# Two attentions and two routed expert layers in one launch: a folded entry, wider routing products and an earlier norm

### What does this kernel compute?

```python
h = tok(x)                                            # 4096 rows of an embedding, columns scaled
h = h + attn0(layernorm(h))                           # 12 heads of 16, rope, causal
t = layernorm(h)                                      # first experts: 8, top 2, gelu gate
h = h + (layernorm(t + moe0(t)) * gamma + beta)
h = h + attn1(layernorm(h))                           # 12 heads of 64, not causal
h = h + moe1(layernorm(h))                            # 8 experts, top 2, logits = t @ router_w.T
```

### What was edited?

Four things are altered. In the first attention the scaling, moments and norm of a sequence are booked eight steps earlier, and the norm of the very first sequence goes to VectorE. In the second attention the entry's norm, scale, shift and sum become two fused passes for each tile on VectorE and an addition of `beta` to `z` on GpSimd; the preparation with its two barriers is spread into the engines' own lists; and the first sequence's norm is again on VectorE, its root ahead of the next gathers. In the routing the counting product of 8 tiles becomes one, the second layer's router gives transposed logits by two 512-wide products and four small transposes instead of eight narrow products, and the numbered marks are made by eight ScalarE passes for each chunk instead of one GpSimd pass.

```diff
# first attention
-    first, last = -66, SEQ_STEPS * (BATCH - 1) + 82
+    first, last = -74, SEQ_STEPS * (BATCH - 1) + 82
+                def first_norm():                                     # on VectorE; the same in the second attention
+                    dve.wait_ge(s["rstd_done"], 2)
+                    for t in range(T):
+                        for to, channels in ((0, slice(0, DIM)), (DIM, slice(CA, DIM))):
+                            width = channels.stop - channels.start
+                            nc.vector.tensor_scalar(xn[:, t, to:to + width], hid[:, t, channels],
+                                                    mv[:, t, 0:1], rstd[:, t:t + 1], ALU.subtract, ALU.mult
+                                                    ).then_inc(s["norm_done"], 1)
-                    if (q := seq_at(n, -74)) is not None and q:
+                    if (q := seq_at(n, -82)) is not None and q:
                         scale_rows(q)
-                    if (q := seq_at(n, -66)) is not None:
+                    if (q := seq_at(n, -74)) is not None:
                         moments(q)
                     if n == first:
                         low_weights()
+                        first_norm()
                         prepare()
-                    if (q := seq_at(n, -66)) is not None:              # GpSimd
-                        normalize(q)
+                    if (q := seq_at(n, -74)) is not None:
+                        root(q)
+                        if q:
+                            normalize(q)
# second attention
-        nc.gpsimd.memset(shift[:, :, :].bitcast(F32), 0.0)
-        nc.all_engine_barrier()
...
-        nc.all_engine_barrier()
-                def entry_norm(q, ts): ...                              # (rows - mean) * rstd
-                def entry_scale(q): ...                                 # * gamma, 768 wide
-                def entry_residual(q): ...                              # z + rows, 768 wide
+                def entry_centre(q, ts):
+                    dve.wait_ge(s["moments3_done"], T * (q + 1))
+                    for t in ts:
+                        rows = hid[:, q * T + t, :]
+                        nc.vector.scalar_tensor_tensor(rows, rows, mv3[:, t, 0:1], w["gamma"][:, :],
+                                                       ALU.subtract, ALU.mult).then_inc(s["centred3"], 1)
+                def entry_finish(q, ts):
...
+                        nc.vector.scalar_tensor_tensor(rows, rows, rstd3[:, t:t + 1], z[:, t, :],
+                                                       ALU.mult, ALU.add).then_inc(s["hid_done"], 1)
                 def entry_shift(q):                                    # GpSimd
-                    pool.wait_ge(s["scaled3"], q + 1)
-                    rows = hid[:, q * T:(q + 1) * T, :]
-                    nc.gpsimd.tensor_tensor(rows, rows, beta, ALU.add).then_inc(s["shifted3"], 1)
+                    pool.wait_ge(s["entered"], 16 * (q + 1))
+                    nc.gpsimd.tensor_tensor(z[:, :, :], z[:, :, :], beta, ALU.add).then_inc(s["shifted3"], 1)
+                    if n == -22:                                       # VectorE
+                        first_norm()
+                    if n == -37:                                       # GpSimd
+                        nc.gpsimd.memset(shift[:, :, :].bitcast(F32), 0.0).then_inc(s["shift_cleared"], 1)
+                    if n == -25:
+                        root(0)
# routing
-            @block.gpsimd
...
-                    nc.gpsimd.tensor_tensor(
-                        numbered_mark[:, c % 2, :, :], tile_mark[:, c % 2, :, :],
-                        const["token"][:, g * G:(g + 1) * G].unsqueeze(2).broadcast_to([P, G, COLS]),
-                        ALU.mult).then_inc(s["tile_marked"], 1)
+                    for i in range(G):                                 # ScalarE
+                        at = g * G + i
+                        ins = nc.scalar.activation(numbered_mark[:, c % 2, i, :], tile_mark[:, c % 2, i, :], ACT.Copy,
+                                                   scale=const["token"][:, at:at + 1])
+                    ins.then_inc(s["tile_marked"], 1)
+                    rows = GATE_HID if first_layer else E
+                    wa, wb = (w["gate_a"], w["gate_b"]) if first_layer else (w["router_a"], w["router_b"])
+                    nc.tensor.matmul(ps_g[0:rows, :], wa[:, :], xTa[:, q % 2, :], start=True, stop=False)
+                    nc.tensor.matmul(ps_g[0:rows, :], wb[:, :], xTb[:, q % 2, :], start=False,
+                                     stop=True).then_inc(s["gate_in_psum"], 1)
...
-                            nc.tensor.matmul(lg, xTa[:, q % 2, tok], w["router_a"][:, :], start=True, stop=False)
-                            ins = nc.tensor.matmul(lg, xTb[:, q % 2, tok], w["router_b"][:, :], start=False, stop=True)
+                            ins = nc.tensor.transpose(lg, lT[:, q % 2, tok], const["ident"][0:E, 0:E])
+                    own = slice(r * G, (r + 1) * G)                    # count
+                    nc.tensor.matmul(ps_c[:, own.start * E:own.stop * E], before[:, :],
+                                     both[:, own, :].rearrange("p t e -> p (t e)"), start=False, stop=False)
                     for t in range(r * G, (r + 1) * G):
-                        nc.tensor.matmul(ps_c[:, t * E:(t + 1) * E], before[:, :], both[:, t, :], start=False, stop=False)
```

More of the change, by code:

```diff
@@ L342, in _, with root @@
             def _(pool):
-                def normalize(q):
+                def root(q):
                     pool.wait_ge(s["moments_done"], T * (q + 1))
@@ L351, in normalize @@
                                             ).then_inc(s["rstd_done"], 1)
+                def normalize(q):
                     pool.wait_ge(s["rstd_done"], 2 * q + 2)
-                    if q:
-                        wait_filled(pool, ("X", (q - 1, 0)))
-                        wait_filled(pool, ("X", (q - 1, 1)))
+                    wait_filled(pool, ("X", (q - 1, 0)))
+                    wait_filled(pool, ("X", (q - 1, 1)))
                     for t in range(T):
@@ L743, in second_attention @@
             turned_in_psum exp_done summed pv_done y_copied den_copied rden_done y_done
-            entered added moments3_done stats3_done rstd3_done normed3 scaled3 shifted3 hid_done
+            entered added moments3_done stats3_done rstd3_done centred3 shifted3 hid_done minus_cleared prepared shift_cleared
             stats2_done moments2_done rstd2_done normed2""")
@@ L770, in second_attention @@
         misc = ctx.enter_context(nc.psum_tensor("c_misc", [P, BANKS, 512], F32))
-        nc.vector.tensor_copy(b_one[CB:P, :], const["bias_rows"][CB:P, 0:1].broadcast_to([CB, SEQ]))
-        nc.vector.memset(minus[:, :].bitcast(F32), 0.0)
-        nc.gpsimd.memset(shift[:, :, :].bitcast(F32), 0.0)
-        nc.all_engine_barrier()
-        for at in (0, HALF):
-            nc.vector.memset(minus[at:at + 1, :].bitcast(F32), -1.0)
-        nc.all_engine_barrier()
         def side(o):
@@ L798, in partial_moments @@
                 def partial_moments(q, ts):
-                    dve.wait_ge(s["hid_done"], q + 1)
+                    dve.wait_ge(s["hid_done"], T * q + ts.stop)
                     for t in ts:
@@ L877, in entry_moments @@
                         nc.vector.bn_aggr(mv3[:, t, :], stats3[:, t, :]).then_inc(s["moments3_done"], 1)
-                def entry_norm(q, ts):
-                    dve.wait_ge(s["rstd3_done"], 2 * q + 2)
+                def entry_centre(q, ts):
                     dve.wait_ge(s["moments3_done"], T * (q + 1))
@@ L883, in entry_norm @@
                         rows = hid[:, q * T + t, :]
[L884 to L888, removed]
-                    rows = hid[:, q * T:(q + 1) * T, :]
-                    nc.vector.tensor_tensor(rows, rows, w["gamma"][:, :].unsqueeze(1).broadcast_to([P, T, DIM]),
-                                            ALU.mult).then_inc(s["scaled3"], 1)
-                def entry_residual(q):
-                    dve.wait_ge(s["shifted3"], q + 1)
-                    dve.wait_ge(s["entered"], 16 * (q + 1))
-                    rows = hid[:, q * T:(q + 1) * T, :]
-                    nc.vector.tensor_tensor(rows, z[:, :, :], rows, ALU.add).then_inc(s["hid_done"], 1)
+                        nc.vector.scalar_tensor_tensor(rows, rows, mv3[:, t, 0:1], w["gamma"][:, :],
+                                                       ALU.subtract, ALU.mult).then_inc(s["centred3"], 1)
+                def entry_finish(q, ts):
+                    dve.wait_ge(s["rstd3_done"], 2 * q + 2)
+                    dve.wait_ge(s["shifted3"], q + 1)
+                    dve.wait_ge(s["centred3"], T * q + ts.stop)
+                    for t in ts:
+                        rows = hid[:, q * T + t, :]
+                        nc.vector.scalar_tensor_tensor(rows, rows, rstd3[:, t:t + 1], z[:, t, :],
```

(80 more changed lines are left out.)

### What did one profiled run look like?

The page is one execution under the profiler, slowest core; times in us unless marked ns, Lnnn a source line. Parts: engine busy times, 40 slices in busy tenths (PEclk is TensorE's granted clock), DMA queues, the critical chain, the costliest instruction groups (busy, mean ns, idle before and its releaser), DMA issues. The chain is left out here.

```text
span 2111.0 us, 32147 instructions
## 1 busy us (share of the span) xinstructions
PE 1857.6 (88%) x10326; PEld 1307.8 (62%) x10326; DVE 1308.3 (62%) x3141; ACT 773.2 (37%) x1496; POOL 1046.7 (50%) x820
## 2 busy tenths in 40 slices
PE   3888888897778954999999999999996879999997
PEld 2666666674666743455555565555555767777776
DVE  3655555661568644788888989888763454444443
ACT  3344444454124322544444444454531012222221
POOL 5444444311153425867767686766551144444443
PEclk9899999998679986999999999999997579999999
DMA  3222222223222321000001000000003212222222
GB/s 92 54 57 62 64 61 69 61 54 118 42 65 73 91 65 38 9 20 13 27 12 31 22 25 22 18 9 9 9 16 157 84 23 37 39 38 37 37 39 25
DMA packets 80770, 96.27 MB, mean 46 GB/s; under 512 B 21117, under 2 KB 65570, under 8 KB 79587
## 3 DMA queue, kind: packets, MB, share of 16 engines
q1 hardware_dynamic: 58196, 63.35, 10.5%
q0 software_dynamic: 21648, 30.69, 7.5%
q10 hardware_dynamic: 768, 0.20, 0.0%
HBM read 48.05 MB, written 26.87 MB: 35 GB/s over the span
## 5 line engine op out<-in xcount | busy, mean ns | idle before, releaser
L244 DVE CUSTOM_DVE_ANT_0 a_junk<-a_scores,attn0.causal_wide 128x128 f32<-128x128 f32 (+3 forms) x384 | 180.7, 487 | 177.0 <-PE a_scores L634 176.1
L1007 POOL TENSOR_TENSOR c_sums<-c_sums,c_probs 128x1024 f32<-128x1024 f32 x96 | 229.7, 2392 | 120.8 <-ACT c_probs L1084 118.6
L1084 ACT ACTIVATE c_probs<-c_turned 128x1024 f32<-128x1024 f32 x192 | 197.0, 1026 | 227.5 <-PE c_turned L1243 227.5
L815 DVE TENSOR_REDUCE c_nmax<-c_scores 128x2 f32<-128x1024 f32 x192 | 230.7, 1201 | 63.4 <-PE c_scores L1229 61.6
L438 ACT ACTIVATE a_probs<-a_turned 128x512 f32<-128x512 f32 (+3 forms) x384 | 162.8, 441 | 206.7 <-PE a_turned L648 200.5
L1634 POOL DMA_INDIRECT out<-ffn_y,ffn_order x71 | 112.9, 1590 | 194.5 <-ACT ffn_y L1741 188.4
L1625 POOL DMA_INDIRECT ffn_x<-ffn_src,ffn_order x142 | 137.3, 967 | 121.4 <-DVE ffn_weight L1691 86.0
L841 DVE RECIPROCAL c_den<-c_den 128x128 f32<-128x128 f32 x192 | 179.3, 938 | 14.4 <-ACT c_den L1122 14.2
L1267 PE MATMUL c_y_ps<-c_probs,c_v 128*64 128x512 f32 x768 | 184.1, 600 | 0.2 <-ACT c_y L1124 0.2
L1670 DVE COPY ffn_mxTa<-ffn_mxT_ps 128x128 f32<-128x128 f32 x142 | 41.2, 290 | 212.6 <-PE ffn_mxT_ps L1762 212.6
L634 PE MATMUL a_scores<-a_k_stack,a_q_stack 97*128 97x128 f32 (+3 forms) x384 | 149.4, 395 | 14.7 <-DVE a_nmax L244 8.0
(11 more groups left out here) (291 smaller groups left out, 4396.1 us busy)
## 6 DMA issues: line engine op xcount, KB each, us to landing
ffn_y<-ffn_y SPq DMA_DIRECT2D x71, 96.0 KB
a_k_stack<-a_hi SPq DMA_DIRECT2D x48, 128.0 KB
a_q_stack<-a_hi SPq DMA_DIRECT2D x96, 64.0 KB
ffn_src<-hid SPq DMA_DIRECT2D x16, 384.0 KB, 3.2
ffn1.up<-in_L_up SPq DMA_DIRECT2D x1, 4608.0 KB, 28.4
a_k_stack<-a_lo SPq DMA_DIRECT2D x24, 128.0 KB
a_q_stack<-a_lo SPq DMA_DIRECT2D x48, 64.0 KB
ffn_acc<-hid SPq DMA_DIRECT2D x8, 384.0 KB, 2.6
```

The costliest lines, as they stand in the source:

```text
L244: nc.vector.tensor_tensor_reduce(junk[:, m % 2, 0:(q + 1) * P], rows_ps[:, m % 2, 0:(q + 1) * P], w["causal_wide"][:, (T - 1 - q) * P:T * ...
L815: nc.vector.tensor_reduce(nmax[:, u % 2, t:t + T + 1:T], rows_ps[:, :, :], AX, ALU.max).then_inc(s["max_done"], 1)
L1007: nc.gpsimd.tensor_tensor(total, before, probs[:, u % 2, j, :, :], ALU.add).then_inc(s["summed"], 1)
L1084: nc.scalar.activation(probs[:, u % 2, j, :, :], cols_ps[:, :, :], ACT.Exp, scale=D1 ** -0.5).then_inc(s["exp_done"], 1)
```

### How fast was the old version?

| | before |
|---|---|
| time, median of 3 runs | 2114.12 us (2112.88 to 2119.43) |
| the profiled execution's own time / its span | 2113.23 us / 2111.0 us |
| TensorE (PE) busy | 1857.6 us, 88% of the span |
| VectorE (DVE) busy | 1308.3 us, 62% |
| GpSimd (POOL) busy | 1046.7 us, 50% |
| ScalarE (ACT) busy | 773.2 us, 37% |
| mean granted TensorE clock | 0.929 |

### What did the forecast say?

TensorE was taken to set the pace in both attentions, with time lost where it waits. The counted gains summed to 72 us, giving 2042 us, in the range 2018 to 2074.

### Faster or slower?

Run time went down by 4.2%.

| | before | after |
|---|---|---|
| time, median of 4 runs | 2116.76 us (2112.88 to 2119.43) | 2029.39 us (2026.36 to 2034.5) |
| ratio after / before | | 0.9583, 95% interval 0.9552 to 0.9614 |
| the profiled execution's own time / its span | 2113.23 / 2111.0 us | 2034.5 / 2032.7 us |

The change takes 87.4 us by the medians. The two profiled executions differ by 78.3 us of span: that of the changed kernel is the longest of its four. Boundaries are starts of TensorE products in the two traces (us from the start of the span), except the last result of the experts, which is the end of a ScalarE pass. An order product is one by which TensorE turns the marks of a chunk into the order of the slots.

What follows compares the result with a forecast made beforehand.

Steps and rivals of the forecast that it cites:

- seven waits of the first attention: First attention: transposes of seven later sequences wait 5.1 us each for GpSimd's norm; booking it earlier regains 32 of 35.8 us.
- first norm on VectorE: First attention, before the first sequence: the norm moved to VectorE behind the weights' split should end about 3 us sooner.
- entry of the second attention: Second attention's start: without a GpSimd barrier and two norm halves of 3.52 us each, some 10 us go.
- folding, in the rest of that attention: Second attention: folding spares VectorE passes in a stage where TensorE is full; nothing counted.
- marks on ScalarE, both routings: Two routings: TensorE waited 26.1 us for GpSimd's marks; eight short ScalarE passes take back half or more, 15 us.
- wider counting products, both routings: Routing: fewer count products are worth 7 us more.
- wide second router: Second routing: wide products gain nothing at the low clock, some 20 us at the high one; 5 us counted.
- the rival of the forecast: Another wait replaces the norm's, and ScalarE marks add about 8 us in both routings: 2122 us; chance of slower 0.02.
- ahead of the leaving norms: First attention, GpSimd: the norm, issued thirteen steps ahead and before the leaving norms, should be done in time; no separate size.
- off the port that VectorE uses: Two routings: eight short ScalarE mark passes avoid VectorE's port and regain half or more of TensorE's waits, 15 us.
- a stage where TensorE is full: Second attention: the reason given for counting nothing for the VectorE passes that folding spares.

### Why was the prediction right?

The forecast was 2042 us (2018 to 2074); 2029.39 us were measured. The main cause was named and sized rightly: in the first attention TensorE's transposes waited about 5.1 us for GpSimd's norm before each of seven sequences, 35.8 us in all, and booking the norm eight steps earlier takes these waits away; the stage became 31.4 us shorter.

| term | forecast, us | measured, us |
|---|---|---|
| seven waits of the first attention | 32 | 31.4 |
| first norm on VectorE | 3 | 3.0 |
| entry of the second attention | 10 | 8.0 |
| folding, in the rest of that attention | 0 | 5.2 |
| marks on ScalarE, both routings | 15 | 4.7 |
| wider counting products, both routings | 7 | 7.5 |
| wide second router | 5 | 19.5 |

The measured column divides two traces by stages and by the runs told below; the marks are the 2.2 and 2.5 us of the two stages of chunks. The counting's 7.5 us are the 5.9 us of the first routing and what is left of 21.1 us in the second when the router's 19.5 are taken out. No run put the counting back alone: its 5.9 us go together with a clock that rose there from 0.75 to 0.81, so that term is a remainder and not shown by itself. The table's measured terms make 79.3 us; the traces lost 1.0 us of it in the two expert stages, which leaves 78.3. The marks fell 10.3 us short and the router gave 14.5 us more than was counted. That these two misses nearly cancelled is luck; the terms of the first attention owe nothing to it.

- **The waits for the norm: right, and shown twice.** The early steps alone, put into the kernel before, gave 2080.51 us against 2114.62, and the waits were gone. With the old steps put back into the changed kernel it took 2064.49 us against 2029.39, and seven waits of 34.9 us together came back. TensorE's busy time in the stage did not change (406.83 and 407.12 us), so nothing was made faster there; idle time went. Nor did another wait take its place, the rival of the forecast: with the early steps alone that stage took 452.9 us, against 484.4.
- **One step of that reasoning had no support.** The forecast added that the norm now goes ahead of the leaving norms (those of the rows that leave the attention) in GpSimd's queue. The waits of before are alike, 4.89 us for the second sequence and 5.17 for the third, where no leaving norm had yet been issued, and 5.14 to 5.15 later. GpSimd was idle for 1.94 us or more ahead of the root, the norm's first step, until VectorE's moments came: the lead was short, not the queue full. The waits of the second and the fourth sequence in the trace of before, and GpSimd ahead of the fourth:

```profile
61.74 1.09 PE L582 MATMUL a_misc<-ident,a_xn 128*128 128x128 f32 x4 [4.89 <-POOL a_xn L359]
...
167.68 1.09 PE L582 MATMUL a_misc<-ident,a_xn 128*128 128x128 f32 x4 [5.15 <-POOL a_xn L359]
```

```profile
153.90 3.99 POOL L396 TENSOR_SCALAR hid<-hid,a_mv,a_rstd 128x192 f32<-128x192 f32 x4
159.85 0.23 POOL L347 TENSOR_SCALAR a_rstd<-a_mv 128x4 f32<-128x4 f32 x1 [1.96 <-DVE a_mv L233]
```

- **The marks were mis-sized: 4.7 us for 15.** The forecast expected eight short ScalarE passes, "off the port that VectorE uses", to take back half or more of TensorE's 26.1 us of waits. The passes are no shorter: they take 2.07 us a chunk against 2.06 of the one on GpSimd. What was regained is VectorE's: its comparison in front of them fell from 1272 to 758 ns when GpSimd no longer worked beside it, and the order products still wait 22.7 us, where it was 26.1.
- **The router was mis-sized: 19.5 us for 5.** The second layer's router became two 512-wide products in place of eight narrow ones. The forecast gave both prices, nothing at the low clock and 20 us at the high one, and counted 5 us between them; the clock came up, from 0.53 in the stage to 0.81, and to 1.00 in its middle. With the narrow products back and the rest of the change kept, the clock was 0.50 again, the stage took 63.5 us in place of 44.0, and the kernel 2050.08 us. That the clock and not the number of products makes them dear is shown by a set of eight at either level of the clock within one run: 4.18 us at the low one, 2.53 us at the high one, where the wide form takes 2.25. The transposes of the rows, the same in both kernels, took 0.42 us each at the low level and 0.27 at the high one (medians). The Trainium skill, "TensorE: Matmul & The Clock Gate", section "What's actually happening", names two states of the array's clock, 1.2 and 2.4 GHz; the two durations agree with two levels. With the wide products added beside the narrow ones the clock rose in part of the stage only, to 0.66 over it, and the kernel took 2068.9 us: the added work was not paid back. Why the clock stays low beside the narrow products remains open: widening them from 8 to 64 columns left it at 0.50.
- **The folding was set at nothing, and gave 5.2 us and part of the entry.** Folding merges the entry's norm, scale, shift and sum in the second attention into fewer VectorE passes. The step that failed is "a stage where TensorE is full": it was full but for short waits, six of which, 1.2 us each, 7.2 us in all, hung on VectorE's 768-wide scaling of 2.94 us. With the entry unfolded in the changed kernel they were back, the stretch took 797.6 us as before the change, against 792.4, and the kernel 2041.43 us. Eight traces bear it out: 789.2 to 792.4 us in the five with the folding, 797.4 to 797.6 in the three without.
- **The entry: 8.0 for 10.** The barriers gave 2.5 us (6.0 to 3.5 us from the last result of the experts to the first gather). The two norm halves, 7.0 us, left GpSimd's queue, but the second sequence's gathers, which now stand behind the first sequence's root, begin 20.9 us after its first gather in place of 19.2 (777.79 to 796.95 us before, 733.45 to 754.32 after). The transposes begin 13.6 us before the first projection, which waits for VectorE; VectorE first sums those gathers, and there lies what the change left.

### What carries over to other kernels?

Where the fullest engine waits the same few microseconds at every turn of a loop, for work that another engine had room to do earlier, look at the step at which that work is booked before anything is made faster: four step numbers were worth 34 us here, and TensorE's busy time stayed the same. When many small products follow one another, read the granted clock of that stage and price both forms at both levels; the same eight took 4.18 us at the low one and 2.53 us at the high one here. And beside a full engine, a long pass of another engine costs where it stands in front of something the full engine needs.

### What did the runs show of the hardware?

- With the narrow router, TensorE was busy throughout by the profile while the clock stayed at 0.50, for 46.3 us of back-to-back transposes, narrow products and counting; 64 columns in place of 8 left it at 0.50. With 512-wide products among them it went up and down (0.59 to 0.82 over parts of 15 to 17 us), and with the wide products alone and the small transposes it was 1.00 in the middle of the stage.
- A ScalarE pass over 72 columns is 340 ns long, and eight follow one another in 2.07 us, so that their starts lie 0.25 us apart ((2.07 - 0.34) / 7). The Trainium skill, "VectorE: DVE Perf Modes", section "The TRN2 errata", gives ScalarE, from SBUF to SBUF, 224 cycles at 1.2 GHz and one for each column where no faster mode divides them, 247 ns for 72 by that table (an estimate): the trace agrees with it for the distance between passes, not for the length of one.
- VectorE's comparison of 576 elements took 1272 ns with GpSimd's multiplication beside it and 758 ns without. The Trainium skill, "GPSIMD Engine Reference", section "Specifications", says that GpSimd shares its SBUF interface with VectorE, in contention with VectorE's instructions that have two SBUF inputs; this comparison has two, and the trace agrees. The scaling by gamma shows more of it: 0.95 to 0.96 us in its two passes at the start of the second attention, with GpSimd idle, and 2.94 us in the six that ran beside GpSimd's sum of probabilities. One of these began at 907.30 us, the sum ended at 909.42 and the pass at 910.24: of its 0.95 us alone some 0.82 were still to do when the sum ended (an estimate from these times), so beside the sum it hardly advanced. Folding does not end this: a fused pass of 192 columns took 0.41 us with GpSimd idle and 2.31 us beside such a sum, but there TensorE shows no wait behind it.
